# Interaction kernel of a recommendation tower: the copy of the layer-0 fields moved from step 4 to step 9 of each slot, rearrangement of the embeddings a slot sooner, and two index buffers

## What was changed

ACT's copy of the layer-0 fields for the next slot moves from step 4 to step 9 of a slot, two steps before DVE uses it. From block 2 on, the transposes of the embeddings run 25 and 22 steps before the block begins instead of 15 and 13 (`x_steps`), the block goes to `scratch` before that slot's `x` loads, and `rows_dram` and `copies` are issued after them, one slot earlier than before. The lookups get their own two index buffers; their steps shift accordingly: 23 steps for block 1 (24 before), 23 for block 2 (34 before), 33 for the later ones (34 before). At the start, the first `x_rep` and `x_rot` are read straight from `scratch`, `x_rot` in seven pieces on two queues, before any copy is issued, and the copies of each column group have their own semaphore.

```diff
-XR0_AT = LAST[0] + 2
+XR0_AT = STEPS - 2
...
-X_AT = (-2 * STEPS + 7, -2 * STEPS + 9)
-TOP_AT = (5 * STEPS + 2, 5 * STEPS + 5, 5 * STEPS + 8, 6 * STEPS + 1, 6 * STEPS + 4)
+TOP_AT = (5 * STEPS + 2, 5 * STEPS + 5, 6 * STEPS + 3, 6 * STEPS + 6, 6 * STEPS + 9)
...
+def x_steps(n):
+
+    first = 4 * STEPS * n - 2 * STEPS
+    return (first + 7, first + 10) if n == 1 else (first - 3, first)
...
 def lookup_steps(n):
-    begin, end = 4 * STEPS * n + X_AT[1] - 4 * STEPS + 5, 4 * STEPS * n + X_AT[0] - 3
-    begin = max(begin, 2)
+    begin, end = x_steps(n - 1)[1] + 4 if n > 1 else 2, x_steps(n)[0] - 4
     return [begin + f * (end - begin) // F0 for f in range(F0)]
...
-        ids_sb = sb("ids_sb", [128, F0], I32)
+        ids_sb = sb("ids_sb", [128, 2, F0], I32)
...
+        def first_rot(queue, tiles):
+
+            queue.wait_ge(x_out, 16 * X_WRITES)
+            rows = scratch[0]
+            for t in tiles:
+                windows = bass.AP(tensor=rows.tensor, offset=rows.offset + t * D * 128,
+                                  ap=[[D * 128, F0], [T0 * D * 128, 3], [1, C]])
+                queue.dma_start(x_rot[0:3 * F0, t], windows).then_inc(rot_in, 16)
...
-            def copy_rows(n):
+            def by_block(n):
+                return scratch[n].rearrange("(r q e) s -> r q (e s)", q=DQ, e=DQ)
+
+            def order_rows(n):
                 sp.wait_ge(x_out, (n + 1) * 16 * X_WRITES)
-                rows = scratch[n].rearrange("(r q e) s -> r q (e s)", q=DQ, e=DQ)
-                sp.dma_start(rows_dram[n].rearrange("q r c -> r q c"), rows).then_inc(rows_out, 16)
-                for q in range(DQ):
-                    for a in range(2):
-                        half = rows[a * T12:(a + 1) * T12, q].unsqueeze(0).to_broadcast([COPIES, T12, C])
-                        to = copies[n, q, a * COPIES:(a + 1) * COPIES].rearrange("k (t c) -> k t c", c=C)
-                        sp.dma_start(to, half).then_inc(copies_out, 16)
+                sp.dma_start(rows_dram[n].rearrange("q r c -> r q c"), by_block(n)).then_inc(rows_out, 16)
+
+            def copy_rows(n, q):
+                for a in range(2):
+                    half = by_block(n)[a * T12:(a + 1) * T12, q].unsqueeze(0).to_broadcast([COPIES, T12, C])
+                    to = copies[n, q, a * COPIES:(a + 1) * COPIES].rearrange("k (t c) -> k t c", c=C)
+                    sp.dma_start(to, half).then_inc(copies_out[q], 16)
...
-            sp.wait_ge(gathered, 16 * F0)
-            load_ids(1)
             sp.wait_ge(pads, 1)
             x_to_scratch(0)
-            copy_rows(0)
+            load_ids(2)
+            sp.wait_ge(x_out, 16 * X_WRITES)
             load_rep(0)
-            load_rot(0)
+            first_rot(sp, range(T0 // 2))
+            copy_rows(0, 0)
+            order_rows(0)
             for c in range(4):
                 load_x(0, c)
+            for q in range(1, DQ):
+                copy_rows(0, q)
             for g in range(SLOTS):
+
+                if g == 3:
+                    order_rows(1)
+                    for q in range(DQ):
+                        copy_rows(1, q)
                 if g % 4 == 3:
                     load_dense(g // 4)
                 if g + 1 < SLOTS:
-                    if (g + 1) % 4 == 0:
-                        copy_rows((g + 1) // 4)
                     load_rep(g + 1)
                     load_rot(g + 1)
+                if g % 4 == 2 and 2 < g and g + 2 < SLOTS:
+                    n = (g + 2) // 4
+                    x_to_scratch(n)
+                    if n + 2 < BT:
+                        load_ids(n + 2)
+                if g + 1 < SLOTS:
                     if g == 0:
                         sp.wait_ge(low_weights, 3)
                     for c in range(4):
                         load_x(g + 1, c)
                 if g % 4 == 2 and g + 2 < SLOTS:
-                    x_to_scratch((g + 2) // 4)
-                    if (g + 2) // 4 + 1 < BT:
-                        load_ids((g + 2) // 4 + 1)
+                    n = (g + 2) // 4
+                    if n == 1:
+                        x_to_scratch(1)
+                        load_ids(3)
+                    else:
+                        order_rows(n)
+                        for q in range(DQ):
+                            copy_rows(n, q)
```

More of the change, by code:

```diff
@@ L47 @@
 COPIES = 8
-X_AT = (-2 * STEPS + 7, -2 * STEPS + 9)
-TOP_AT = (5 * STEPS + 2, 5 * STEPS + 5, 5 * STEPS + 8, 6 * STEPS + 1, 6 * STEPS + 4)
+TOP_AT = (5 * STEPS + 2, 5 * STEPS + 5, 6 * STEPS + 3, 6 * STEPS + 6, 6 * STEPS + 9)
 SIDE_LAG = 2
-END = SLOTS * STEPS + 3 * STEPS
+END = SLOTS * STEPS + 4 * STEPS
 SPLIT = {n: [first + nf + i for layer, first, nf, np_ in sorted(CHUNKS) if layer == n for i in range(np_)]
@@ L98, in instance @@
     return sum(has_chunk(s) for s in range(t + 1) if s % STEPS in LAST.values()) - 1
-SIDES = sorted([(4 * STEPS * n + at, "x", n, i) for n in range(BT) for i, at in enumerate(X_AT) if n > 0]
+def x_steps(n):
+    first = 4 * STEPS * n - 2 * STEPS
+    return (first + 7, first + 10) if n == 1 else (first - 3, first)
+SIDES = sorted([(at, "x", n, i) for n in range(1, BT) for i, at in enumerate(x_steps(n))]
                + [(4 * STEPS * n + at, "top", n, i) for n in range(BT) for i, at in enumerate(TOP_AT)])
@@ L186, in build @@
         copies = nc.dram_tensor("copies", (BT, DQ, 2 * COPIES, T12 * C), FP32, kind="Internal").ap()
-        ids_in = sem("ids_in")
+        ids_in = [sem(f"ids_in{b}") for b in range(2)]
         gathered = sem("gathered")
@@ L197, in build @@
         rows_out = sem("rows_out")
-        copies_out = sem("copies_out")
+        copies_out = [sem(f"copies_out{q}") for q in range(DQ)]
         rep_in = sem("rep_in")
@@ L246, in load_rep @@
                     sp.wait_ge(x0_ready, g)
[L247 to L250, removed]
+                if g == 0:
+                    rows = by_block(0)[0:F0, 0]
+                else:
+                    if g % 4 == 0 or g == 1:
+                        sp.wait_ge(rows_out, (g // 4 + 1) * 16)
+                    rows = rows_dram[g // 4, g % 4, 0:F0]
+                sp.dma_start(x_rep[0:3 * F0], rows.unsqueeze(1).to_broadcast([F0, 3, C])).then_inc(rep_in, 16)
             def load_rot(g):
-                if g > 0:
-                    sp.wait_ge(mult_s, chunks((g - 1) * STEPS + LAST[0]))
+                sp.wait_ge(mult_s, chunks((g - 1) * STEPS + LAST[0]))
                 rows = rows_dram[g // 4, g % 4]
@@ L265, in load_x @@
                     sp.wait_ge(mult_s, chunks(t))
-                if g % 4 == 0 and c == 0:
-                    sp.wait_ge(copies_out, (g // 4 + 1) * 16 * 2 * DQ)
+                if c == 0:
+                    sp.wait_ge(copies_out[g % 4], (g // 4 + 1) * 16 * 2)
                 rows = copies[g // 4, g % 4, :, 5 * c * C:5 * (c + 1) * C]
@@ L272, in load_ids @@
             def load_ids(n):
-                sp.dma_start(ids_sb[:], ids[n * 128:(n + 1) * 128, :]).then_inc(ids_in, 16)
+                sp.dma_start(ids_sb[:, n % 2], ids[n * 128:(n + 1) * 128, :]).then_inc(ids_in[n % 2], 16)
             def load_dense(n):
@@ L280, in _ @@
             load_ids(0)
+            load_ids(1)
             sp.dma_start(ident[:], ident_dram).then_inc(ident_in, 16)
@@ L321, in lookup @@
                     emb[:, f * D:(f + 1) * D], None, tables[f],
-                    bass.IndirectOffsetOnAxis(ids_sb[:, f:f + 1], 0)).then_inc(gathered, 16)
+                    bass.IndirectOffsetOnAxis(ids_sb[:, n % 2, f:f + 1], 0)).then_inc(gathered, 16)
             def low_part(t):
@@ L356, in add_up @@
                     pool.wait_ge(added[name], 3 * n + q)
-            pool.wait_ge(ids_in, 16)
+            pool.wait_ge(ids_in[0], 16)
             for f in range(F0):
@@ L363, in _ @@
                     if f == 0:
-                        pool.wait_ge(ids_in, (n + 1) * 16)
+                        pool.wait_ge(ids_in[n % 2], (n // 2 + 1) * 16)
                         pool.wait_ge(side_ready, side_count("x", n - 1, 1))
@@ L465, in _ @@
             x_side(0, 1, 2)
+            first_rot(act, range(T0 // 2, T0))
             copy_x0(0)
@@ L499, in multiply @@
                     if t % STEPS == 0:
-                        dve.wait_ge(rot_in, (g + 1) * 16)
+                        dve.wait_ge(rot_in, (g + T0) * 16)
                         dve.wait_ge(x0_ready, g + 1)
```

## The program it belongs to

```python
e = jnp.stack([tbl_0[ids[:, 0]], tbl_1[ids[:, 1]], ...], axis=1)        # (2048, 39, 16)
# three layers, fields x0 = e, xk = e, then the 64 hidden maps
z = jnp.einsum('bhd,bkd,hks->bsd', x0, xk, W) + b[None, :, None]
z = jax.nn.relu(z)
if idx != n_layers - 1:
    half = z.shape[1] // 2
    xk = z[:, :half, :]
    direct.append(z[:, half:, :])
else:
    direct.append(z)
logit = jnp.sum(jnp.concatenate(direct, axis=1), axis=-1)               # (2048, 256)
h = jnp.concatenate([z, dense_ctx], axis=1)       # z is logit here, dense_ctx (2048, 16)
h = jnp.maximum(h @ W_top1 + b_top1, 0.0)         # 272 -> 512
h = jnp.maximum(h @ W_top2 + b_top2, 0.0)         # 512 -> 256
y = h @ W_top3
```

## The kernel as it stood

| what | value |
|---|---|
| median of 3 runs | 2896.61 us (2895.5 to 2905.06) |
| the profiled execution | 2895.71 us, span 2893.9 us |
| PE busy | 2633.8 us (91%) |
| POOL busy | 2042.4 us (71%) |
| DVE busy | 1707.4 us (59%) |
| ACT busy | 917.1 us (32%) |
| mean granted TensorE clock, of full speed | 0.965 |
| POOL `low`, line 333, 1024 instructions | 1282 ns each |
| POOL lookup, line 320, 624 instructions | 954 ns each |
| DMA, mean | 182 GB/s, 0.72 to 0.80 busy in the middle of the run |
| ACT's wait for `x_rep` between 740 and 765 us | 9.3 us, once |

### Profiler output for the unedited kernel

One profiled execution on the slowest core, in us unless ns is written; L12 is line 12 of the kernel. 1 busy time (PEld: TensorE's weight loads), 2 busy tenths in 40 slices (PEclk: granted clock), 3 DMA queues, 4 the chain that ended last, 5 costly groups with the idle time before them and its releaser, 6 DMA issues.

```text
span 2893.9 us, 22167 instructions
## 1 busy us (share of the span) xinstructions
PE 2633.8 (91%) x7824; PEld 1448.8 (50%) x7824; DVE 1707.4 (59%) x723; ACT 917.1 (32%) x1177; POOL 2042.4 (71%) x1812
## 2 busy tenths in 40 slices
PE   0498999989998998999999999998999999999998
PEld 0254545545454554545545454554545445454554
DVE  1265666656565665656656556665656556556663
ACT  0133333333233233333333233333323323333332
POOL 6286868677686877767687685867868577685545
PEclk9899999999999999999999999999999989999998
DMA  3988687786876878687687777778688677777850
GB/s 102 215 203 200 163 211 195 174 213 166 205 184 178 197 182 220 159 207 188 167 208 189 196 167 207 187 178 217 165 197 196 185 174 189 197 167 199 199 145 1
DMA packets 120016, 527.66 MB, mean 182 GB/s; under 512 B 21312, under 2 KB 47056, under 8 KB 79392
## 3 DMA queue, kind: packets, MB, share of 16 engines
q1 hardware_dynamic: 99904, 521.08, 71.9%
q0 software_dynamic: 19968, 5.15, 2.1%
q10 hardware_dynamic: 32, 0.01, 0.0%
HBM read 518.29 MB, written 57.68 MB: 199 GB/s over the span
## 4 chain that ended last, share of the span: by engine, by line
PE 72%; POOL 12%; issue 6%; DVE 5%; DMA 2%; ACT 1%; SPq 0%; POOLq 0%; DVEq 0%; ACTq 0%
PE z L586 48%; PE z L598 8%; PE z L594 7%; PE z L593 7%; POOL low L333 7%; DVE prod L512 5%; POOL emb L320 4%; POOL total L343 1%; ACT high L452 1%; DMA x_rep<-rows_dram 1%; PE side L567 1%; PE side L563 1%; PE side L561 1%; DMA copies<-scratch 1%; PE side L562 0%
## 5 line engine op out<-in xcount | busy, mean ns | idle before, releaser
L512 DVE TENSOR_TENSOR prod<-x,y 128x2560 f32<-128x2560 f32 x512 | 1429.0, 2819 | 670.1 <-PE z L598 426.7
L333 POOL TENSOR_TENSOR low<-prod,high 128x512 fp32r<-128x512 f32 x1024 | 1286.8, 1282 | 658.1 <-ACT high L452 601.2
L452 ACT ACTIVATE high<-prod 128x1024 fp32r<-128x1024 f32 x512 | 540.5, 1058 | 1158.1 <-DVE prod L512 1156.6
L586 PE MATMUL z<-prod,w2f 128*128 128x512 f32 x1536 | 752.0, 628 | 4.3 <-DVE prod L512 4.3
L586 PE MATMUL z<-prod,w1f 128*128 128x512 f32 x1536 | 704.5, 595 | 18.7 <-DVE prod L512 18.7
L320 POOL DMA_INDIRECT emb<-in_tbl,ids_sb x624 | 595.2, 954 | 165.6 <-issue 128.9
L512 DVE TENSOR_TENSOR prod<-x_rot,x 128x1024 f32<-128x1024 f32 (+1 forms) x192 | 268.4, 1399 | 473.9 <-PE z L598 402.6
L586 PEld LDWEIGHTS z<-prod,w2f 128*128 128x128 f32 x1536 | 306.9, 201 | 327.0 <-issue 308.2
L586 PE MATMUL z<-prod,w0f 128*128 128x512 f32 x896 | 404.0, 597 | 40.8 <-DVE prod L512 40.8
L586 PEld LDWEIGHTS z<-prod,w1f 128*128 128x128 f32 x1536 | 288.4, 190 | 285.8 <-issue 247.2
L593 PE MATMUL z<-high,w2h 128*128 128x512 f32 x512 | 308.3, 602 | 55.3 <-ACT high L452 55.3
(11 more groups left out here) (39 smaller groups left out, 845.2 us busy)
## 6 DMA issues: line engine op xcount, KB each, us to landing
x<-copies SPq DMA_DIRECT2D x256, 1280.0 KB, 17.7
x_rot<-rows_dram SPq DMA_DIRECT2D x64, 1638.0 KB
copies<-scratch SPq DMA_DIRECT2D x128, 320.0 KB
x_rep<-rows_dram SPq DMA_DIRECT2D x64, 234.0 KB
emb<-in_tbl,ids_sb POOLq DMA_INDIRECT x624, 6.5
rows_dram<-scratch SPq DMA_DIRECT2D x16, 480.0 KB, 4.5
scratch<-x_t SPq DMA_DIRECT2D x16, 256.0 KB, 2.4
x<-in_w SPq DMA_DIRECT2D x2, 1280.0 KB, 9.6
```

Of the source, the lines that this page charges most:

```text
L333: ins = nc.gpsimd.tensor_tensor(low[:, k % RING_L, i], prod[:, k % RING_S, nf + i], high[:, k % RING_H, i].bitcast(FP32), ALU.subtract)
L452: nc.scalar.activation(high[:, k % RING_H, 0:np_], prod[:, k % RING_S, nf:nf + np_], ACT.Copy).then_inc(high_p, 1)
L512: nc.vector.tensor_tensor(prod[:, k % RING_S, 0:nf + np_], a, b, ALU.mult).then_inc(mult_s, 1)
L586: ins = nc.tensor.matmul(bank, wf[layer][:, FULL[layer].index(first + i)], prod[:, k % RING_S, i], start=begin and i == 0, stop=end and i ...
```

## Forecast, written ahead of the run

PE was taken to bound the kernel, busy about 95% of the time in the middle. From 2896.6 us, 110 for the boundaries and 27 for the start came off and 12 for lookups came on: about 2771 us, range 2720 to 2840.

## Measured

New time over old: 0.969, so faster.

The kernel after took 2810.18 us (median of 4 runs, 2805.03 to 2814.22), the kernel before 2899.15 us. The ratio is 0.969, with a 95% interval of 0.9666 to 0.9715: 3.1% faster, some 89 us. The profiled execution's span fell from 2893.9 to 2807.0 us.

The account below looks back on a forecast made before the run.

Parts of the forecast that it names:

- main term: At the block boundaries, copy at step 9 and earlier rearrangement remove PE's idle time and slow clock: 110 us gained.
- The clock's part: At each block boundary, about 3 us of slow work at clocks of 0.91 and 0.50, beside 5.5 us idle.
- the 110 us: Gain counted for 15 block boundaries of 8.5 us each, about 128 us, lowered to 110.
- The cut from 128 to 110: At the block boundaries, gain lowered from about 128 to 110 us because POOL's waits elsewhere stay.
- The start: At the kernel's start, layer 1 begins near 95 us in place of 121.45: about 27 us gained.
- The price of the lookups: POOL's lookups come closer together: about 6 us lost in block 2 and as much later, 12 us in the sum.
- block 2's denser lookups: 39 lookups in 23 steps, with POOL's other work, stand against about 91 us of PE work: about 6 us lost.
- later waits: After block 2, denser waits of PE on POOL's `low` parts, 78.9 us before the change: about 6 us lost.

## Review

### Why the prediction was right in its main term and wrong in two others

**The main cause: ACT no longer stands at step 4 behind a late `x_rep`.** The prediction was that each block boundary loses 5.5 us of PE's idle time and 3 us of slow clock, because ACT, which works in order, waits there for a transfer while its `high` parts and its read of layer 0 queue up behind it. That held. Moving the copy from step 4 to step 9 alone gained 114 us (2891.92 to 2777.99 us, ratio 0.9603). Of this, 110.4 us lie in the 15 blocks from the read of layer 2 for slot 0 to that for slot 60, 7.4 us for each, and 5.2 us ahead of them. PE's 55.3 us of waits for `high`, 15 of them, are gone with the copy's step alone; with the whole change one wait of 11.4 us is left, at the start. The clock's part was real too: the granted clock was 0.50 of full speed right behind the gap and stays at 1.00 there now, and the mean rose from 0.965 to 0.981. The Trainium skill, page "TensorE: Matmul & The Clock Gate", Part 1, says that the gate has two levels, 1.2 and 2.4 GHz, and follows how busy the engine has been; the trace agrees, with 0.50 behind the gap and 1.00 where PE didn't run dry.

**How the 110 us came out so near.** The forecast counted 8.5 us for each boundary, or 128 us, and used 110. The 3 us of slow clock were taken from whole windows of 5 us, which counts part of PE's idle time twice. By PE's busy time in them (2.31 us at 0.91 and 4.25 us at 0.50) it is 2.3 us, so 7.8 us for each and 117 us. The cut from 128 to 110, for POOL's waits that stay, had no row behind it. The mechanism was right, and that the number met the 110.4 us measured is in part luck.

**Which part of the change does it.** The prediction gave the gain to the copy's step and the earlier rearrangement together. The runs separate them. With the step put back to 4 and all else kept, the kernel took 2878.52 us, only 13 us under the 2891.92 of before: `x_rep` was still 6.7 us late at a boundary, against 10.2. The copy's step needs no help: at step 9 the old rearrangement is early enough.

**The start: 27 us were forecast, and nothing was gained.** This term failed, in two steps. The first is the reading of the wait: the `x_rep` in flight for 32.95 us, and layer 1 of slot 0 beginning only at 121.45 us, were put down to the order of the first transfers. But that `x_rep` was slot 1's, and layer 1 of slot 0 doesn't need it. ACT stood before it at step 4 of slot 0, with the read of layer 0 behind it in its order, so this was the same wait as at the boundaries. With only the copy moved to step 9, layer 1 began at 108.32 us; with the new start but the copy at step 4, at 124.94 us. The second is that a sooner start of layer 1 was taken as a gain for the whole. With all of the change it began at 90.67 us, yet at the end of slot 0's layer 2 only 3.5 us were left, and at slot 4 the kernel was 7.5 us behind the one before. Six copies now occupy SyncE's queue from 84.27 to 104.4 us, ahead of slot 1's `x_rep` and `x_rot`, so DVE waited 23.90 us for that `x_rot`, and ACT 17.28 us for that `x_rep`. With the copies put first again the ratio was 0.9689, against 0.969, and that trace reads layer 2 of slot 0 at 153.4 us in place of 166.9. So the new order of the start gained nothing, and may have cost up to 10 us.

**The price of the lookups: 12 us were set down, and the rest of the change cost about 25.** The copy alone has a ratio of 0.9603 and the whole change 0.969, a difference of 0.0087, or 25 us. In the traces the difference is 27.9 us: 20.9 in the one block from slot 0 to slot 4, 5.3 in the twelve from slot 8 to slot 56, and 1.7 at the start. The prediction set down 6 us for block 2's denser lookups, which fall into that first block, and 6 for later waits. The place was right, but 6 us stood there for 20.9. What was missed is a stop of POOL ahead of lookups 114, 227, 340, 453 and 566. It is there before the change as well, for 3.24 to 7.82 us, and the prediction didn't read it. A pause of three steps ahead of these lookups, with the rate of lookups kept, took the whole change from a ratio of 0.969 to 0.9543, thus 42 us off, and the kernel with the copy alone from 0.9603 to 0.9511, thus 27 us. So 15 us of the 25 go away with the pause. It isn't that the stops are so much longer with the change. They last 42.7 us in all against 37.0 with the copy alone, and the pause shortens them by about 30 us in both. The rest must lie in where they fall, which no run took apart, and neither did one put the tower's moved steps (`TOP_AT`) back alone.

**The sum.** 2771 us were forecast, in a range of 2720 to 2840, and 2810.18 measured, 39 us above the forecast. The copy's step came out at 114 us where 110 were set down, the start at about nothing for 27, and the rest's price at 25 for 12. By these, 2896.6 - 114 + 25 = 2808 us.

**What stays open.** Slots 0 to 4 take 21 us longer with the whole change (185.5 us) than with the copy alone (164.6), and the pause removes 11 of them (174.7). The other 10 are seen but not tested. About 5 lie before slot 4's first product, where DVE waits 9.5 us for the `x_rot` of slot 4 in place of 5.5. About 5 lie behind it, where PE waits 6.8 us for `low` in place of 2.4. With block 1's second transpose one step sooner the first part shrank by 3.9 us, but the stop ahead of lookup 114 grew from 8.62 to 11.4 us, and the block stayed at 185.2 us.

### What to carry to other kernels

An engine that works in order should reach a wait for a transfer as late as its result allows: a copy moved from seven steps ahead of need to two was worth 114 us of 2892, because everything behind it had been waiting too. Find out which slot a late transfer belongs to before pricing its wait. Here the start's `x_rep` was the next slot's, and its wait was the boundaries' own. Ask of each part of a combined change what it does alone; here one line held all the gain, and the rest gave a fifth of it back. When the first round's transfers are brought forward, look at where the second round's then stand in the queue: slot 1's `x_rep` was issued 20 us later, and that ate the sooner start.

### What the runs showed of the hardware

POOL's indirect lookups stop once in every 113. In the kernels before and after and in all six variants of them, the stops lie ahead of the same numbers, 114, 227, 340, 453 and 566, though the time of one of them differs by up to 152 us. Without a pause the stops last 5.87 to 11.4 us in the kernels with the copy at step 9, while a lookup lands 7.8 us after issue in the median of the kernel after. With lookups held back for three steps, three of the five are 0.9 us or less. That a stop lasts until the lookups in flight have landed fits this, but was not measured by itself: two stops stayed at 4.31 and 6.79 us in spite of the pause in the whole change, and 4.01 was left of one with the copy alone. The Trainium skill, page "DMA: Bandwidth & Descriptors", section "SWDGE vs HWDGE vs iDMA", says that POOL writes the descriptors of its transfers into rings in SBUF, which the DMA engines drain. A ring that has come to its end would make a stop after a fixed number of lookups; no run here shows the ring itself.
